# A second bank pair in a feed-forward loop, f32 transposes after two norms, and GpSimd's work at other times

**Trace summary.** The page is one execution under the profiler, slowest core; times in us unless marked ns, Lnnn a source line. Parts: engine busy times, 40 slices in busy tenths (PEclk is TensorE's granted clock), DMA queues, the critical chain, the costliest instruction groups (busy, mean ns, idle before and its releaser), DMA issues.

```text
span 411.5 us, 13362 instructions
## 1 busy us (share of the span) xinstructions
PE 296.9 (72%) x5349; PEld 202.4 (49%) x5349; DVE 281.6 (68%) x590; ACT 218.8 (53%) x426; POOL 171.6 (42%) x128
## 2 busy tenths in 40 slices
PE   0388979998945589973456870407599999999970
PEld 0345656554544122210455850304488878787850
DVE  3774894599985745577742129694298989898973
ACT  3645716657723658762652244500177777777750
POOL 5300074068320345659900032000547777777640
PEclk9999979999975559999557987555599999999995
DMA  4103666541008399900000430200101111111104
GB/s 151 48 4 74 143 201 137 139 142 58 5 2 280 110 355 417 390 7 2 0 2 3 163 129 0 102 0 0 33 29 41 41 37 41 40 41 40 35 18 156
DMA packets 31178, 37.20 MB, mean 90 GB/s; under 512 B 20964, under 2 KB 23524, under 8 KB 29716
## 3 DMA queue, kind: packets, MB, share of 16 engines
q1 hardware_dynamic: 28628, 32.55, 24.0%
q0 software_dynamic: 2496, 3.84, 3.0%
HBM read 29.33 MB, written 7.14 MB: 89 GB/s over the span
## 4 chain that ended last, share of the span: by engine, by line
PE 36%; DVE 11%; issue 4%; ACT 2%; DMA 2%; SPq 1%; POOL 0%; POOLq 0%; DVEq 0%; ACTq 0%
PE ps L840 16%; PE ps L851 5%; PE ps L747 2%; PE ps L804 2%; PE ps L760 2%; PE ps L852 2%; DVE arena L1187 1%; PE ps L780 1%; ACT arena L1008 1%; DVE arena L1168 1%; PE ps L820 1%; PE ps L438 1%; PE ps L731 1%; PE ps L722 1%; DVE arena L1450 1%
## 5 line engine op out<-in xcount | busy, mean ns | idle before, releaser
L840 PE MATMUL ps<-arena 128*128 128x128 f16 x936 | 75.6, 227 | 2.2 <-issue 2.0
L1044 ACT ACTIVATE arena<-ps 128x384 f32<-128x384 f32 x78 | 38.2, 490 | 55.0 <-PE ps L840 52.7
L840 PEld LDWEIGHTS ps<-arena 128*128 x936 | 55.1, 99 | 13.0 <-issue 4.7
L1133 POOL DMA_INDIRECT arena<-rows_x,arena x39 | 38.3, 981 | 52.9 <-DVE arena L1465 40.7
L1502 DVE TENSOR_TENSOR arena<-ps,arena 128x384 f32<-128x384 f32 x78 | 43.4, 556 | 11.4 <-ACT arena L1044 9.5
L1145 POOL DMA_INDIRECT parts<-arena x39 | 39.8, 1021 | 20.6 <-DVE arena L1491 12.4
L1092 POOL TENSOR_TENSOR arena<-arena 128x1024 f32<-128x1024 f32 x8 | 23.4, 2943 | 57.0 <-DVE arena L1242 39.9
L1487 DVE TENSOR_TENSOR arena<-arena 128x384 f16<-128x384 f32 x78 | 42.8, 549 | 0.1
L1113 POOL TENSOR_TENSOR arena<-arena 64x768 f16<-64x768 f32 x16 | 26.2, 1640 | 39.7 <-ACT arena L976 39.7
L1030 ACT CAST arena<-arena 128x384 f16<-128x384 f32 x78 | 39.2, 503 | 0.2 <-DVE arena L1502 0.2
L851 PE MATMUL ps<-arena 128*128 x234 | 38.3, 227 | 1.0 <-DVE arena L1487 0.8
(11 more groups left out here) (207 smaller groups left out, 628.7 us busy)
## 6 DMA issues: line engine op xcount, KB each, us to landing
arena<-in_wc SPq DMA_DIRECT2D x8, 1024.0 KB, 7.2
arena<-in_w SPq DMA_DIRECT2D x16, 384.0 KB, 5.1
c_dram<-arena SPq DMA_DIRECT2D x32, 128.0 KB, 2.8
arena<-c_dram SPq DMA_DIRECT2D x16, 256.0 KB, 4.0
arena<-in_w SPq DMA_DIRECT2D x1, 1536.0 KB, 6.2
arena<-in_numbers SPq DMA_DIRECT2D x1, 1024.0 KB, 8.3
rows_x<-arena SPq DMA_DIRECT2D x1, 1024.0 KB, 3.8
arena<-parts SPq DMA_DIRECT2D x8, 128.0 KB, 2.3
```

The costliest lines, as they stand in the source:

```text
L840: mm = pe.matmul(bank(2 * w + half)[:, c * P:(c + 1) * P], wt.rearrange("p a n -> p (a n)"), xb[b % 2][:, i * P:(i + 1) * P], start=(i == ...
L1044: act.activation(s32[half], bank(half)[:, 0:HALF], ACT.Silu).then_inc(s_rdy, 1)
L1133: pool.indirect_dma_start(xg[b % 4], None, rows_x, bass.IndirectOffsetOnAxis(ap=row_i[:, b:b + 1], axis=0)).then_inc(gathered[b % 4], 16)
```

**Timings so far.**

| what | us |
|---|---|
| time, median of 3 runs (lowest to highest) | 413.59 (413.45 to 413.71) |
| the profiled execution: time, and its span | 413.45, 411.5 |
| PE busy in the span | 296.9 (72%) |
| VectorE / ScalarE / GpSimd busy | 281.6 / 218.8 / 171.6 |
| Gelu of steps 4, 5 and 6 starts at | 153.99, 156.47, 158.95 |
| last product of the first feed-forward ends at | 188.32 |
| DFT starts (line 722), Legendre matmuls start (line 731) | 204.57, 209.29 |
| router logits of the second feed-forward start and end (line 709) | 261.35, 262.38 |
| expert blocks start (line 820) | 293.2 |

**Reference program.**

```python
x = x + _L0_conv_ref(_ln_c(x), ...)     # window attention, 8 heads, biased scores, normalised by mean and std
t = t + _L0_ffn_ref(_ln_t(t), ...)      # 8 experts, gelu(x W1 + b1) W2 + b2, all computed, two best gates are not zero
x = x + _L1_conv_ref(_ln_c(x), ...)     # DFT along longitude, Legendre transform, channel mixing per mode, and back
t = t + _L1_ffn_ref(_ln_t(t), ...)      # 8 experts, silu(x w1) * (x w3), then w2; only the two chosen experts matter
def _ln_t(v, eps=1e-05):
    m = jnp.mean(v, axis=-1, keepdims=True)
    s = jnp.var(v, axis=-1, keepdims=True)
    return (v - m) / jnp.sqrt(s + eps)
```

**Change tried.** Hidden matmuls of the first feed-forward use two bank pairs in turn (banks 0, 1 and 6, 7) and run four steps ahead. The gate rows of steps 13 and 14 go to banks that the hidden matmuls have left, and the last transposes go in halves. The norms before the DFT and before the second feed-forward are transposed in f32; DFT and router logits become f32 matmuls. ScalarE copies all transposed groups of three norms. The f16 split of the rows for the gather is done later. The Legendre weights are scaled earlier. GpSimd makes two of the four mask tables within the loop and two after the norm; w2 is loaded one step earlier, and split in two parts before the last norm.

```diff
+        def hbank(it):
+            return bank(it % 2 + 6 * (it // 2 % 2))
+        def gbank(it):
+            return bank(it % 2 + {13: 0, 14: 6}.get(it // 2, 2))
...
+            sp.wait_ge(c_rdy, 3)
+            sp.dma_start(w2f, inp["w2"]).then_inc(ld_w2, 16)
             sp.wait_ge(c_rdy, 4)
-            sp.dma_start(w2f, inp["w2"]).then_inc(ld_w2, 16)
...
-            def norm_transposes_f32():
+            def norm_transposes_f32(L):
                 for g in range(NG):
-                    pe.wait_ge(ln_xn, NG + g + 1)
+                    pe.wait_ge(ln_xn, NG * L + g + 1)
                     for j in range(2):
                         src = xc[:, 4 * g + 2 * j:4 * g + 2 * j + 2, :].rearrange("p j c -> p (j c)")
-                        mm = pe.transpose(bank(g // 2)[:, (g % 2) * 256 + j * P:(g % 2) * 256 + (j + 1) * P], src, identF[:])
-                    if g % 2:
-                        mm.then_inc(ln_tp, NG // 2)
+                        mm = pe.transpose(bank(g)[:, j * P:(j + 1) * P], src, identF[:])
+                    mm.then_inc(ln_tp, 1)
+            def logits(n):
+                pe.wait_ge(xs_hi, NG * (2 if n == 0 else 4))
+                for j in range(NT):
+                    r = j % 2
+                    rows = slice(64 * r, 64 * r + 64)
+                    mm = pe.matmul(lbank(n, r)[:, 8 * (j // 2):8 * (j // 2) + 8], XT[rows, (j // 2) * P:(j // 2 + 1) * P],
+                                   small[rows, 8 * n:8 * n + 8], start=True, stop=True)
+                mm.then_inc(lg_rdy, 1)
...
                 def hidden(t):
-                    if t >= 1:
-                        pe.wait_ge(g_rdy, 2 * t)
+                    if t >= 2:
+                        pe.wait_ge(g_rdy, 2 * t - 2)
...
-                        pe.matmul(bank(r), W1p[rows, e, :], XW(XT, f)[rows], start=True, stop=True).then_inc(h_rdy, 1)
+                        pe.matmul(hbank(2 * t + r), W1p[rows, e, :], XW(XT, f)[rows], start=True, stop=True).then_inc(h_rdy, 1)
                 def gate_rows(t):
-                    if t >= 1:
-                        pe.wait_ge(gm_rdy, 2 * t)
+                    if t in (13, 14):
+                        pe.wait_ge(g_rdy, 2 * t + 4)
+                    elif t >= 1:
+                        pe.wait_ge(gm_rdy, 2 * (13 if t == 15 else t))
...
-                for t in range(3):
+                for t in range(4):
                     hidden(t)
...
-                    if t + 3 < 16:
-                        hidden(t + 3)
+                    if t + 4 < 16:
+                        hidden(t + 4)
...
-                for k in range(4):
-                    for i8 in range(8):
-                        i = 8 * k + i8
-                        col = (i % 16) * P + (i // 16) * 64
-                        for n, xs in enumerate((XH, XL)):
-                            mm = pe.matmul(bank(4 + k)[0:64, i8 * 64:(i8 + 1) * 64], xs[:, col:col + 64], FW[:],
-                                           start=(n == 0), stop=(n == 1))
+                for half in range(2):
+                    for jj in range(8):
+                        for r in range(2):
+                            rows = slice(64 * r, 64 * r + 64)
+                            col = jj * P + 64 * half
+                            mm = pe.matmul(bank(4 + 2 * half + r)[0:64, jj * 64:(jj + 1) * 64], XT[rows, col:col + 64],
+                                           FW[rows, :], start=True, stop=True)
                     mm.then_inc(a_rdy, 1)
...
# ScalarE
+                if L:
+                    for g in range(NG):
+                        act.wait_ge(ln_tp, NG * L + g + 1)
+                        act.copy(*transposed(L, g)).then_inc(xs_hi, 1)
                     return
...
+            def legendre():
+                act.wait_ge(gm_rdy, 32)
...
+                act.wait_ge(ld_w2, 16)
+                for n in range(2):
+                    act.copy(W2hi[:, 24 * n:24 * n + 24, :], w2v[:, 24 * n:24 * n + 24, :]).then_inc(w2_hi, 1)
                 act.wait_ge(t_rdy, 1)
                 act.copy(YT[:, 0:4, :, :].rearrange("p g r n -> p (g r n)"), bank(2)).then_inc(yt_rdy, 1)
             def ffn1():
-                act.wait_ge(ld_w2, 16)
-                act.copy(W2hi, w2v).then_inc(w2_hi, 1)
                 norm(3, 7)
+                act.wait_ge(lg_rdy, 2)
+                act.copy(tile_logits(1), lbank(1, 1)[:, 0:64].rearrange("p (a e) -> p a e", e=8)).then_inc(lg_read, 1)
+                row_hi(3)
                 gates()
...
# GpSimd
+            def parity(n, b):
+                pool.wait_ge(ld_pc, 32)
+                pool.tensor_scalar(PRI[n][:, :, b, :], pctr, pmask[:, 2 * n + b:2 * n + b + 1], None,
+                                   ALU.mult).then_inc(pri_rdy, 1)
             for n in range(16):
                 pool.wait_ge(st_hi, n + 1)
                 half = W13[64:P, n % 8, n // 8, :]
                 pool.tensor_tensor(half, stage[n % 4][64:P], half, ALU.subtract).then_inc(st_done, 1)
+                if n in (6, 11):
+                    pool.wait_ge(st_done, n + 1)
+                    parity(n // 8, 0)
+                    pool.wait_ge(pri_rdy, n // 8 + 1)
             pool.wait_ge(st_done, 16)
             pool.memset(SXF, 0.0).then_inc(sx_zero, 1)
-            pool.wait_ge(ld_pc, 32)
+            pool.wait_ge(ln_xn, 3 * NG)
             for n in range(2):
-                for b in range(2):
-                    ins = pool.tensor_scalar(PRI[n][:, :, b, :], pctr, pmask[:, 2 * n + b:2 * n + b + 1], None, ALU.mult)
-            ins.then_inc(pri_rdy, 1)
-            pool.wait_ge(w2_hi, 1)
-            pool.tensor_tensor(W2lo, w2v, W2hi, ALU.subtract).then_inc(w2_rdy, 1)
+                parity(n, 1)
+            for n in range(2):
+                part = slice(24 * n, 24 * n + 24)
+                pool.wait_ge(w2_hi, n + 1)
+                pool.tensor_tensor(W2lo[:, part, :], w2v[:, part, :], W2hi[:, part, :], ALU.subtract).then_inc(w2_rdy, 1)
...
# VectorE, last transposes of the first feed-forward
-                keep(1)
-                add(1)
+                keep(1)
+                add(2)
+                add(3)
...
                 ins = dve.tensor_tensor(OR, numbers, pos_h.unsqueeze(1).broadcast_to([P, P, 32]), ALU.is_equal)
                 ins.then_inc(map_in, 1)
+                row_lo(3)
```

More of the change, by code:

```diff
@@ L222, in build @@
         LD_SMALL, C_OUT, LD_F0 = 15 * 16, 16 * 16, 3 * 16
-        XD = {1: 2, 2: 2 + 2, 3: 2 + 2 + 2}
-        HL = {0: 0, 2: NG, 3: 2 * NG}
+        XD = {1: 2, 2: 2 + 4, 3: 2 + 4 + 2}
+        HL = {0: 0, 3: NG}
         ld_f0, ld_wc, ld_gi, ld_pc, ld_st, ld_w2 = (sem("ld_f0"), [sem(f"ld_wc{n}") for n in range(8)], sem("ld_gi"),
                                                     sem("ld_pct"), [sem(f"ld_stage{n}") for n in range(4)], sem("ld_w2"))
-        b2_hi, f0_rdy, gh_hi = [sem(s) for s in ("ffn0_bias_hi", "ffn0_bias_ready", "gates_hi")]
+        b2_hi, f0_rdy = [sem(s) for s in ("ffn0_bias_hi", "ffn0_bias_ready")]
         lanes, lane_rdy, sel_rdy = sem("lanes_summed"), sem("lanes_ready"), sem("selectors_ready")
@@ L249, in build, with spectrum, transposed @@
             "tp_ready", "xb_ready")]
-        def spectrum(k):
-            return XF[0:64].rearrange("p m r i -> p (m r) i")[:, :, 8 * k:8 * k + 8].rearrange("p n i -> p i n")
+        def spectrum(half, r):
+            i0 = 16 * half + r
+            return XF[0:64].rearrange("p m r i -> p (m r) i")[:, :, i0:i0 + 15:2].rearrange("p n i -> p i n")
+        def transposed(L, g):
+            dst, src = XT[:, 256 * g:256 * g + 256], bank(g)[:, 0:256]
+            if L != 2:
+                return dst, src
+            return (dst.rearrange("p (j o b t) -> p j o b t", j=2, o=2, b=2),
+                    src.rearrange("p (j b o t) -> p j o b t", j=2, b=2, o=2))
         def mixing(n):
@@ L265, in modes, with lbank, tile_logits @@
             return Y[0:64].rearrange("p r o m -> p (r o) m")[:, :, 8 * mb:8 * mb + 8].rearrange("p n m -> p m n")
+        def hbank(it):
+            return bank(it % 2 + 6 * (it // 2 % 2))
+        def gbank(it):
+            return bank(it % 2 + {13: 0, 14: 6}.get(it // 2, 2))
+        def lbank(n, r):
+            return bank((3 if n == 0 else 7) - r)
+        def tile_logits(r):
+            return lg.rearrange("p (a r) e -> p a r e", r=2)[:, :, r, :]
         def bcol(kind, hg):
@@ L425, in _, with norm_transposes @@
         def _(pe):
-            def norm_transposes(L):
-                if L == 0:
-                    pe.wait_ge(ld_small, LD_SMALL)
+            def norm_transposes():
+                pe.wait_ge(ld_small, LD_SMALL)
                 for g in range(NG):
[L431 to L434, removed]
+                    pe.wait_ge(ln_lo, g + 1)
                     for s in range(2):
-                        dst = bank((2 * g if L == 0 else 2 * (g % 2)) + s).bitcast(F16)
+                        dst = bank(2 * g + s).bitcast(F16)
                         for j in range(4):
```

(144 more changed lines are left out.)

40 lines of the change are left out of this document (14 added, 26 removed).

**Outcome.** Faster: a run takes 3.8% less time than it did.

The changed kernel takes 399.01 us (median of four runs) against 413.53 before; the ratio is 0.9619, with a 95% interval of 0.958 to 0.9658. Of the four runs one took 545.99 us and is left out of the ratio; the other three took 395.06, 397.53 and 400.49 us, with a median of 397.53. The profiled execution took 397.53 us, its span is 395.7 us (before: 413.45 and 411.5).

What follows compares the result with a forecast made beforehand. Where the change acts, a chain of waits, not one engine, bounds the kernel. Gains of 2.6, 1.2, 0.5, 5.1, 1.5, 1.5 and 1.3 us sum to 13.7, giving 400.0 us, range 396.0 to 405.0.

Steps and rivals of the forecast that it cites:

- The forecast for this step: Two norms: f32 transposes gain 5.1 us before the DFT and, net of dearer router logits, 1.5 at the third norm.
- GpSimd out of VectorE's way: Moving GpSimd's work earlier speeds centring: 1.5 us at the third norm, about 1.3 in the norm before the DFT.
- twelve steady steps: First feed-forward: a second bank pair shortens the step from 2.48 to 2.26 us, 2.6 us over 12 steps.
- the last ones: Last steps of the first feed-forward: gate rows no longer wait for the products, about 1.2 us gained.
- The forecast's 2.26 us a step: First feed-forward: TensorE's own order remains, outputs 1.01 us, gate rows at most 0.41, hidden about 1.05.
- behind the first: First feed-forward's ring: Gelus await matmuls refilling the bank pair just emptied, ScalarE idle 0.49 us a step; a second pair opens it.
- the loop's lead: First feed-forward: GpSimd's new insertions may hold up a staged load, which this lead should mostly hide; no size given.
- The way to a slower end: TensorE's clock rises some eight steps later in the loop, matmuls take twice as long, kernel about 416 us; slower 0.04.

**Why the prediction was right, and where its sum was not.**

The forecast was 400.0 us (396 to 405), from a sum of 13.7 us; the measured median is 399.01 us against 413.53 before, and the profiled execution took 397.53 us.

**The main cause is the f32 transposes after two norms.** They take away the f16 split, make 8 transposes out of 32, and drop the low halves' copies, all of which stood in series between the last normalised group and the first matmul that needs it. With the f16 route put back in both norms, and everything else as changed, the kernel took 403.48 us; the stretch from the last product of the first feed-forward to the DFT grew from 9.51 to 14.70 us and that from the last addition to the second router's first maximum from 11.92 to 13.45 us, 6.7 us together. With the second bank pair and GpSimd's new times taken out instead, so that mainly the f32 transposes were left, it took 402.61 us, and the same stretches were 6.0 and 2.0 us shorter than before the change. The forecast for this step was 5.1 and 1.5 us, net of logits that become dearer; putting the f16 route back cost 5.2 and 1.5. The logits went from 1.03 to 3.58 us, as the same matmuls had shown earlier in the old trace. One thing in the 5.2 us was not seen: before the change the low halves took 3.33 us beside GpSimd's mask tables at the norm before the DFT, and 2.49 at the third norm, where GpSimd did nothing (255.71, timeline of the kernel before):

```profile
255.71 2.49 DVE L1187 TENSOR_TENSOR arena<-arena 128x512 f16<-128x512 f32 x4
```

So some 0.8 us of that price is GpSimd's, not the split's.

**GpSimd out of VectorE's way: right at the third norm, too high before the DFT.** The forecast was 1.5 us at the third norm and 1.3 before the DFT. Beside GpSimd's split of w2 the centring of a group took 1.93 us before the change; it takes 0.42 now. With GpSimd's old times, one bank pair and the f32 transposes, it took 1.76 us, and the two stretches were 1.35 and 0.74 us longer than in the changed kernel; with one bank pair alone they did not change (0.02 us at most), so this is GpSimd's share. Not every GpSimd instruction does this. Before the change, the centring at 192.10 us ran beside the last part of GpSimd's clearing (185.60 to 192.53) in 0.42 us, while the next, at 192.89, beside the first mask table, took 1.12 (timeline of the kernel before):

```profile
185.60 6.93 POOL L1115 MEMSET arena<- 128x8192 f32 x1
...
192.10 0.42 DVE L1168 SCALAR_TENSOR_TENSOR arena<-mu,arena 128x256 f32<-128x256 f32 x1
...
192.62 12.20 POOL L1119 TENSOR_SCALAR arena<-arena,small 128x1024 f32<-128x1024 f32 x4
192.89 1.12 DVE L1168 SCALAR_TENSOR_TENSOR arena<-mu,arena 128x256 f32<-128x256 f32 x1
```

The Trainium skill says so on its page "SBUF — State Buffer", section "Who interferes with whom": a VectorE instruction with two inputs in SBUF contends with a GpSimd instruction that reads SBUF, not with one that only writes it. These rows agree: 1.12 us beside the table, which reads, and 0.42 beside the clearing, which only writes.

**The loop: the sum came near, its terms did not.** The forecast took 2.6 us from twelve steady steps (2.48 to 2.26 us each) and 1.2 from the last ones, 3.8 together. The stretch of the loop became 3.23 us shorter. With the single bank pair put back, everything else as changed, it was 1.88 us longer; over three executions with one pair (53.39 to 54.74 us) and three with two (50.98 to 51.51) the pair is worth 1.9 to 3.8 us. But the steady part gave little of it. The old trace has only six steps of 2.48 us, from the product at 155.38 to that at 170.25, not twelve; in the changed kernel the same six took 14.25 us, 2.38 each (151.83 to 166.08):

```profile
155.38 1.29 DVE L1357 TENSOR_TENSOR arena<-arena,ps 128x512 f32<-128x512 f32 x2 [0.90 <-PE ps L661]
...
170.25 1.29 DVE L1357 TENSOR_TENSOR arena<-arena,ps 128x512 f32<-128x512 f32 x2 [1.19 <-PE ps L661]
```

```profile
166.08 1.28 DVE L1378 TENSOR_TENSOR arena<-arena,ps 128x512 f32<-128x512 f32 x2 [1.15 <-PE ps L678]
```

That is 0.62 us. Of the other 2.61 us, 1.62 came before the first of these products and 0.99 after the last. (The forecast's 2.26 us a step is also not the sum of the parts that it names, 1.01, at most 0.41 and 1.05, unless the gate rows take 0.2.) Two things were missed. First, a second ring stood behind the first: a Gelu waits until the product three steps back has freed one of six buffers, and the hidden matmuls two steps ahead wait for that Gelu. With eight buffers the step fell to 2.19 us in the steady part. Second, the transfers were already full in this loop (407 to 419 GB/s from 150 to 170 us before, 407 to 412 after), and ScalarE waits 4.8 us for staged weight blocks, against 0.7 before. The prediction said that the loop's lead would mostly hide GpSimd's insertions; that step failed. With the two mask tables taken out of the loop the waits were 2.0 us, which lies between those of two kernels with one bank pair and no tables in the loop (0.7 before the change, 2.4 with the f32 transposes alone); with the tables in the loop they were 3.3 to 4.8, also with one pair (4.4). So the second pair alone is not shown to raise them. They need the full transfers too: with the eight 1 MB loads issued after the staged blocks, the waits were gone and the stretch 1.6 us shorter still. With eight buffers, a faster step, they rose to 8.3 us, and most of that step's gain was given back.

**What was not in the sum, and where luck helped.** In the profile, 1.26 us came between the start of the Legendre matmuls and that of channel mixing. These 64 matmuls took 3.68 us before the change, at a granted clock of 0.5 (1.2 GHz), and 2.33 us after it, with mean grants of 0.82 from 194 to 198 us and 0.61 from 198 to 202. With the f16 route put back they took 2.08 us, with the f32 transposes alone 2.28, so this gain is of neither. With eight Gelu buffers, where nothing from the DFT on is changed, they took 3.68 us again, at a granted clock of 0.5 from 190 to 206 us (timeline of that kernel):

```profile
198.81 3.68 PE L744 MATMUL ps<-arena 64*64 64x64 f32 x64 [1.20 <-DVE arena L1412]
```

So the gain is not assured by the change; why the clock differs there is not settled. Another 1.48 us lie in the first 82 us, whose code did not change but for one VectorE instruction of 0.18 us. In seven executions of the changed kernel and its variants this part took 79.23 to 83.49 us, so it is to be read as variation and not as gain. Without these 2.7 us the span would be 13.1 us shorter, near the 13.7 of the sum. That the sum comes so near is in part luck: the steady steps gave 0.6 us where 2.6 were forecast, and 1.6 us came ahead of them, where the sum had nothing. The variation also limits what the times can show: the changed kernel with one bank pair, with the masks moved or with the weights late differs from it by less than the runs of each differ among themselves, and only the stretches, one execution each, can tell them apart; that of the loop differs by 0.5 us between two executions of the same loop (51.51 and 50.98).

**The way to a slower end** did not come about. The forecast's slower case had TensorE's full clock come eight steps later in the loop; it came about 1.6 us sooner after the first router's logits (the first product whose matmuls ran at the full clock starts 18.0 us after them, not 19.6). That is the 1.62 us won before the steady steps, and no sure gain either: in the six variants of the changed kernel this product started 17.0 to 20.6 us after the logits.

**What to carry to other kernels.**

Where a norm's output must be turned before the next matmul, count what stands in series between the last normalised group and that matmul: an f16 split buys cheaper matmuls with a split, a second transpose and more copies, and here that cost 5.2 us before the DFT (some 0.8 of them because GpSimd worked beside it), and 1.5 us even where the f32 matmul behind it was 2.5 us dearer. When a ring of buffers is opened, count in the trace how many steps run at the steady pace, and look for the next ring and for the loads, before adding up the gain. Move a reading GpSimd instruction away from VectorE's work with two SBUF inputs, but into a place where nothing waits for the queue behind it.

**What the runs showed that was not expected.**

The wait named for a Gelu in the changed loop was its matmuls, which had been done for 2.2 us; the real release was a product freeing a buffer (the product ended at 155.00, the Gelu started at 155.09), as the step of 2.19 us with eight buffers showed.

The start of the attention varies by 4.3 us between executions of the same code (79.23 to 83.49 us to its first reciprocal, seven executions). Between the executions of before and after the difference is there by the copies of the first position terms (33.92 against 32.15 us for the third of them); what causes it was not tried.
